# A recommendation tower's second layer, computed by matmuls of 64 stationary rows in alternation in place of 128

### What is the reference?

```python
# e: 32 embedding rows of 16 values for each of 1024 examples, gathered by ids
x0 = xk = e                                            # (B, 32, 16)
for W in (W0, W1, W2):                                 # three layers of 64 units
    xk = relu(einsum('bmd,bhd,mhk->bkd', x0, xk, W))   # (B, 64, 16)
    outs.append(sum(xk, axis=2))
z = concatenate(outs, axis=1)                          # (B, 192)
h = concatenate([z, dense_ctx], axis=1)                # (B, 208)
h = maximum(h @ W_top1 + b_top1, 0)                    # 208 -> 512
h = maximum(h @ W_top2 + b_top2, 0)                    # 512 -> 256: "second layer"
y = h @ W_top3                                         # 256 -> 1
```

### Which lines change?

Every matmul of `hidden2` becomes two, each with 64 of the 128 stationary rows (examples). The first writes partitions 0 to 63 of the bank, the second partitions 64 to 127. The moving operands (the bias row and 256 columns of the weights) stay the same and are read once by each half. The eighth group's code (`mlp_last`) is not touched.

```diff
             def hidden2(g):
 
+
                 pe.wait_ge(h1_ready, MLP1 // P * (g + 1))
-                nc.tensor.matmul(h2_acc, ones_row[:], bt2_row_sb[:], start=True, stop=False)
+                halves = [slice(GROUP // 2 * a, GROUP // 2 * a + GROUP // 2) for a in range(2)]
+                for some in halves:
+                    nc.tensor.matmul(h2_acc[some, :], ones_row[:, some], bt2_row_sb[:], start=True, stop=False)
                 for k in range(MLP1 // P):
-                    mm = nc.tensor.matmul(h2_acc, h1[:, k, :], wt2_sb[:, k, :], start=False,
-                                          stop=(k == MLP1 // P - 1))
+                    for some in halves:
+                        mm = nc.tensor.matmul(h2_acc[some, :], h1[:, k, some], wt2_sb[:, k, :], start=False,
+                                              stop=(k == MLP1 // P - 1))
                 mm.then_inc(h2_done, 1)
```

### What did one profiled run look like?

The page is one execution under the profiler, slowest core; times in us unless marked ns, Lnnn a source line. Parts: engine busy times, 40 slices in busy tenths (PEclk is TensorE's granted clock), DMA queues, the critical chain, the costliest instruction groups (busy, mean ns, idle before and its releaser), DMA issues.

```text
span 625.1 us, 11610 instructions
## 1 busy us (share of the span) xinstructions
PE 609.5 (98%) x3722; PEld 260.5 (42%) x3722; DVE 584.3 (93%) x301; ACT 266.2 (43%) x1772; POOL 435.0 (70%) x262
## 2 busy tenths in 40 slices
PE   6899999999999999999999999999999999999998
PEld 2455656554333333333334333343334333333334
DVE  1588999989999999999999999999999999999995
ACT  0303020222173644717265471746438263654541
POOL 5778788788888888888888888888888880000000
PEclk9999999999999999999999999999999999999999
DMA  6547347758749184673928367380846739184200
GB/s 206 162 137 212 116 124 248 200 134 264 229 115 289 55 246 155 194 227 103 302 57 246 142 184 239 108 296 26 256 166 183 237 92 291 46 251 155 70 14 0
DMA packets 60871, 105.94 MB, mean 169 GB/s; under 512 B 16402, under 2 KB 28164, under 8 KB 60820
## 3 DMA queue, kind: packets, MB, share of 16 engines
q1 hardware_dynamic: 48306, 97.34, 49.1%
q10 hardware_dynamic: 4322, 5.88, 3.4%
q0 software_dynamic: 8192, 2.11, 3.3%
HBM read 72.55 MB, written 2.10 MB: 119 GB/s over the span
## 4 chain that ended last, share of the span: by engine, by line
PE 84%; DVE 7%; DMA 4%; issue 3%; POOL 1%; ACT 1%; SPq 0%; DVEq 0%
PE banks L895 55%; PE banks L783 8%; PE banks L868 7%; PE banks L764 5%; DVE prod L624 5%; DMA xrep<-x_scratch 2%; PE banks L794 2%; PE banks L906 2%; DVE prod L612 2%; PE banks L915 2%; POOL emb L253 1%; PE banks L913 1%; PE banks L832 1%; ACT squares L437 0%; DMA emb<-in_table,rows_sb 0%
## 5 line engine op out<-in xcount | busy, mean ns | idle before, releaser
L253 POOL DMA_INDIRECT emb<-in_table,rows_sb x256 | 434.5, 1697 | 77.9 <-issue 77.6
L612 DVE TENSOR_TENSOR prod<-xrep,yrep 128x2048 f32<-128x2048 f32 x207 | 458.5, 2285 | 6.2 <-PE banks L895 6.1
L895 PE MATMUL banks<-prod,w_sb 128*64 128x512 f32 x1664 | 373.4, 594 | 1.7 <-ACT y_all L501 0.8
L895 PEld LDWEIGHTS banks<-prod,w_sb 128*64 128x64 f32 x1664 | 116.7, 137 | 227.7 <-issue 213.3
L519 ACT ACTIVATE pieces_out<-y_all 128x16 f32<-128x16 f32 x800 | 159.0, 204 | 1.3
L519 ACT ACTIVATION_READ_ACCUMULATOR pieces_out<-y_all (+1 forms) x800 | 152.2, 190 | 0.0
L437 ACT ACTIVATE squares<-banks 128x1024 f32<-128x1024 f32 x60 | 58.2, 1024 | 82.9 <-PE banks L764 82.9
L868 PE MATMUL banks<-prod,w_sb 128*64 128x256 f32 x768 | 86.9, 381 | 2.9 <-DVE prod L624 2.0
L624 DVE TENSOR_TENSOR prod<-xrep,banks 128x2048 f32<-128x2048 f32 x28 | 62.0, 2281 | 10.8 <-DMA xrep<-x_scratch 8.9
L868 PEld LDWEIGHTS banks<-prod,w_sb 128*64 128x64 f32 x768 | 53.8, 137 | 35.2 <-issue 7.2
L783 PE MATMUL banks<-squares,w_sb 128*64 128x512 f32 (+1 forms) x272 | 63.7, 568 | 0.5 <-ACT squares L447 0.5
(11 more groups left out here) (53 smaller groups left out, 117.6 us busy)
## 6 DMA issues: line engine op xcount, KB each, us to landing
xrep<-x_scratch SPq DMA_DIRECT2D x112, 512.0 KB, 6.4
yrep<-y_all SPq DMA_DIRECT2D x94, 256.0 KB, 4.5
xrep<-x_scratch SPq DMA_DIRECT2D x32, 256.0 KB, 5.0
emb<-in_table,rows_sb POOLq DMA_INDIRECT x256, 3.9
yrep<-y_all ACTq DMA_DIRECT2D x10, 256.0 KB
yrep<-y_all SPq DMA_DIRECT2D x14, 128.0 KB
x_scratch<-emb SPq DMA_DIRECT2D x52, 32.0 KB
w_sb<-in_w ACTq DMA_DIRECT2D x2, 512.0 KB, 7.0
```

Source lines behind the costliest of these rows:

```text
L253: nc.gpsimd.indirect_dma_start(emb[slot][:, j * DIM:j * DIM + DIM], None, table, bass.IndirectOffsetOnAxis(ap=rows_sb[:, JS * p + j:JS * p ...
L612: nc.vector.tensor_tensor(prod[t % RING][:], xr[:, t:t + 1, :].to_broadcast([P, SS, COLS]), yr[:], ALU.mult).then_inc(prod_ready, 1)
L895: mm = nc.tensor.matmul(to[UNITS * c:UNITS * c + UNITS, :], w[:, t, s, :], prod[t % RING][:, s, HALF * c:HALF * c + HALF], start=(t == 0 a ...
```

### What were the times without the change?

| | before |
|---|---|
| median time | 627.39 us |
| profiled execution: its time / its span | 626.87 / 625.1 us |
| PE (TensorE matmuls) busy | 609.5 us (98%) |
| DVE (VectorE) busy | 584.3 us (93%) |
| DVE idle before the product tiles (L612), of it waiting for PE's L895 | 6.2 us, 6.1 us |
| POOL (GpSimd) busy | 435.0 us (70%) |
| ACT (ScalarE) busy | 266.2 us (43%) |
| chain that ended last: PE / DVE / DMA | 84% / 7% / 4% |
| granted TensorE clock | 1.0 of full speed |

### Did it help?

New time over old: 0.9977, so close to no change.

| | before | after |
|---|---|---|
| median time (11 runs each) | 627.38 us | 625.41 us |
| ratio, with 95% interval | | 0.9977 (0.9966 to 0.9988), or 1.4 us less (0.8 to 2.1) |
| span of the profiled execution | 625.1 us | 623.4 us |
| PE / DVE busy | 609.5 / 584.3 us | 608.3 / 584.4 us |
| DVE idle at L612, waiting for PE's L895 | 6.1 us | 6.2 us |

The account below looks back on a forecast made before the run. The prediction took TensorE to set the pace in the steady part. Five calls at 0.54 us (2.7 us) plus 0.3 us from the seventh gave 627.4 - 3.0 = 624.4 us, 8 times in 10 between 623.6 and 626.0.

Parts of the forecast that it names:

- TensorE sets the pace and what it saves comes out of the round: Around hidden2: TensorE's chain has no gap, so its savings shorten the 73.3 us round, up to VectorE's 1.07 us idle.
- the halves overlap, at 0.107 us a pass: In hidden2: alternating half-width passes start every 0.107 us, so 20 of them take 2.15 us.
- the way to a slower kernel of about 638 us: In hidden2: halves not overlapping, 0.24 us for each of 20 passes, 4.8 us a call; chance of slower 0.03.
- a call becomes 0.54 us shorter: Each hidden2 call: 2.54 us plus 0.15 us behind it, less 2.15 us; five calls pass on 2.7 us in full.
- the products use the same form: Behind the hidden2 call: product passes have the halves' form, so the 0.15 us there goes too.
- the forecast size: Whole kernel: 3.0 us less time, from 627.4 to 624.4 us.
- 1.92 us for eight passes: Layer part of hidden2 before the change: 8 full-width passes in 1.92 us, taken as 0.24 us each.
- the sixth call gives nothing: hidden2 call near 571 us: no gain, as VectorE works without a pause from 557 us until 615.9 us.
- the seventh gives 0.3 us: hidden2 call near 594 us: only shortens TensorE's lag behind the last product, by 0.3 us or so.

### Why was the prediction half right?

The main cause of the measured gain is that hidden2 now has two changes of form around it in place of three, where the form of a matmul is its number of contraction rows and of stationary rows. The change out of hidden2, 0.15 us, went away, and the two at the borders of the bias became 0.04 us cheaper each. The round of two batch pairs, from one call of hidden2 to the next, shrank by that, from 73.26 to 73.02 us. The halves themselves save nothing: sixteen half-width passes of the layer and eight full-width ones both take 1.73 us where the bias ahead has their form.

With the halves and a bias of 128 contraction rows every pass around hidden2 has one form, and a call is 0.43 + 1.73 us with 8.58 us behind it. The excess over that in the chain of waits, in us, in each kernel:

| | into the bias | bias to layer | out of the layer | sum | round |
|---|---|---|---|---|---|
| before | 0.19 | 0.19 | 0.15 | 0.53 | 73.26 |
| the change | 0.15 | 0.15 | 0 | 0.30 | 73.02 |
| only the layer in halves | 0.19 | 0.15 | 0 | 0.34 | 73.06 |
| full width, bias of 128 rows | 0.20 | 0 | 0.15 | 0.35 | 73.07 |
| halves, bias of 128 rows | 0 | 0 | 0 | 0 | 72.72 |

The round follows the sum, in every kernel, within 0.02 us, but for one round in each of two traces, in which the chain runs through a pause of ScalarE of over 5 us: 73.33 us with the change and 72.87 us with halves and the bias of 128 rows. How the sum falls to the three borders is less firm, as the timeline of PE sets the starts of the same groups up to 0.18 us earlier than the chain. The rounds need no such split: three changes of form cost 0.54 us before, two cost 0.30 us with the change, 0.34 and 0.35 us in the two kernels between. That is 0.15 to 0.18 us for each.

The same price stands elsewhere in the kernel before. Two groups of sixteen product passes in its chain, the first behind matmuls of 32 contraction rows and 128 stationary rows (L764), the second behind passes of its own form (L783):

```profile
240.85 3.58 PE banks L895 x16
...
256.82 3.43 PE banks L895 x16
```

The difference is 0.15 us.

- That TensorE sets the pace and what it saves comes out of the round: right. In a repeat of the changed kernel five calls of 0.25 us gave 1.23 us from the first call to VectorE's last reduction.
- That the halves overlap, at 0.107 us a pass: right (0.108 us, as the layer's sixteen passes take 1.73 us where nothing borders on them), and the way to a slower kernel of about 638 us, halves that do not overlap, did not happen.
- That a call becomes 0.54 us shorter: wrong, and this is the step that failed. It became 0.23 us shorter in the chain and 0.24 us in the round. The prediction took twenty passes at 0.107 us, 2.15 us, and put the borders at nothing, because "the products use the same form". It had itself priced the way in and out of the full-width form at 0.15 us each, but it did not count the bias, whose stationary operand has one contraction row and not 128, as another form; it named that row only as a way in which the halves might fail to overlap. The two borders of the bias stayed, 0.15 us each in the chain. With the bias given 128 rows as well, the round shrank by 0.54 us, and the kernel took 2.4 us (1.6 to 3.3) less than before: near the forecast size, but for another kernel.
- Behind that lies a misreading of the rows: 1.92 us for eight passes was read as 0.24 us a pass, and so as slower than two half passes. With the bias of 128 rows ahead of them the same eight took 1.73 us, 0.216 us each, which is two halves of 0.108 us. The 0.19 us was a border.
- That the sixth call gives nothing: right. That the seventh gives 0.3 us: wrong, it gave nothing. From VectorE's last wait for TensorE to its last reduction it is 60.60 us before, 60.59 us after, and 60.59 us also with all borders gone. VectorE works through its products without a pause there and then waits the same 1.90 us for ScalarE in each of these, so neither call counts.

In the sum, 5 x 0.54 + 0.3 = 3.0 us should have been 5 x 0.25 + 0 = 1.25 us, inside the measured 0.8 to 2.1 us. That the median of 625.41 us still fell between the forecast bounds of 623.6 and 626.0 us is the width of the range and scatter, not the mechanism: the repeat of the same kernel has a median of 626.07 us, just outside them.

The Trainium skill, "TensorEngine Tiling (Array Packing)", Tiling Modes, says that changing the tiling mode, as opposed to moving to another tile of the same mode, drains TensorE. The traces agree with that rule as far as they reach: by the rounds, each change in the number of stationary rows or of contraction rows around hidden2 cost 0.15 to 0.18 us, and alternation between the two halves cost nothing (1.73 us for sixteen half passes as for eight full ones). A drain as such is not seen in them.

### What carries over to other kernels?

Splitting a matmul of 128 contraction and 128 stationary rows did not shorten it here (1.73 us for the layer either way); it paid only because it put the matmul in the form of its neighbours, mostly by the one change of form that went away (0.15 to 0.18 us each here). Look at both numbers of the form in the profile, contraction rows and stationary rows (1*64 or 128*64 in a timeline of PE): the bias added as a matmul of one contraction row is an island between two such borders, and in the changed kernel filling it to 128 rows removed 0.30 us a call. And before dividing a run of few passes by their number, ask whether the run's borders are in it; compare with a long run of the same form.

### What did the runs show of the hardware that was not expected?

The last microseconds scatter with TensorE's clock, and in every kernel here some executions have a mean clock below 1.0. Views of stretches at the end (stretch, length, busy time and count of PE, PEld, DVE, ACT, POOL, then granted clock, DMA share and GB/s), first of the kernel with full width and the bias of 128 rows, then of the changed kernel's repeated run:

```profile
617.00:619.00 2.00, 1.68 (x17) 1.47 (x16) 0.59 (x3) 0.47 (x2) 0.00 (x0) 1.00 0.00 0
619.00:622.00 3.00, 2.96 (x14) 3.00 (x15) 0.34 (x1) 0.15 (x1) 0.00 (x0) 0.52 0.00 0
```

```profile
616.70:618.50 1.80, 1.57 (x16) 1.48 (x17) 0.39 (x3) 0.49 (x2) 0.00 (x0) 1.00 0.00 0
618.50:620.30 1.80, 1.78 (x16) 1.80 (x16) 0.32 (x1) 0.13 (x1) 0.00 (x0) 1.00 0.00 0
```

TensorE had been busy in much the same way in both (1.68 of 2.00 us, 1.57 of 1.80 us), and in the first its clock fell to about half (the level of 1.2 of 2.4 GHz), in the second it stayed whole. Why is not shown. The group of fourteen matmuls at that place took, in the two chains of waits:

```profile
619.04 3.26 PE banks L976 x14
```

```profile
618.52 1.81 PE banks L980 x14
```

That is 1.45 us, more than the whole change is worth, in code that the change does not touch. A difference of this size is to be read between marks inside the two traces, as here from one call to the next, and not from two spans.
